# Decoder layer on one core: two of three low parts of the context activations on GpSimd

### What does this kernel compute?

```python
x = _layernorm(x + attention(x), axis=-1)            # 16 heads, 1024 x 128
x1 = einsum('eth,efh->etf', x, ctx); h = gelu(x1) * x1
x = _layernorm(x + einsum('etf,efh->eth', h, ctx))   # ctx: 6404 x 128, used three times
x = _layernorm(x + experts(x), axis=-1)              # 8 experts, grouped top 2
```

### What does the change do?

GpSimd makes the low part of block k where k % 3 is 1 or 2, VectorE where it is 0; before, odd and even k. The semaphores and their counts follow. With it 68 low parts are made by GpSimd and 34 by VectorE; the work itself is the same.

```diff
+def low_by_pool(k):
+    return k % 3 != 0
+
+def low_count(k):
+    return sum(1 for m in range(k + 1) if low_by_pool(m) == low_by_pool(k))
...
-        xa_low = (sem("xa_low_even"), sem("xa_low_odd"))
+        xa_low = (sem("xa_low_vector"), sem("xa_low_pool"))
...
             for k in range(XA):
-                if k % 2 == 1:
+                if low_by_pool(k):
                     rows = FR if k % XJ == FB else P
                     pool.wait_ge(xa_high, k + 1)
                     nc.gpsimd.tensor_tensor(hid_lo[0:rows, k % 4, :], hid[0:rows, k % 3, :],
...
-                pe.wait_ge(xa_low[k % 2], k // 2 + 1)
+                pe.wait_ge(xa_low[low_by_pool(k)], low_count(k))
...
                 if k >= 3:
-                    ve.wait_ge(xa_low[(k - 3) % 2], (k - 3) // 2 + 1)
+                    ve.wait_ge(xa_low[low_by_pool(k - 3)], low_count(k - 3))
                 V.tensor_tensor(hid[0:rows, k % 3, :], gelu[0:rows, k % 2, :], cross_bank(k)[0:rows, :], ALU.mult).then_inc(xa_hid, 1)
-                if k % 2 == 1:
+                if k and not low_by_pool(k - 1):
                     low(k - 1)
```

### Where does the old version spend its time?

The page is one execution under the profiler, slowest core; times in us unless marked ns, Lnnn a source line. Parts: engine busy times, 40 slices in busy tenths (PEclk is TensorE's granted clock), DMA queues, the critical chain, the costliest instruction groups (busy, mean ns, idle before and its releaser), DMA issues.

```text
span 450.2 us, 7833 instructions
## 1 busy us (share of the span) xinstructions
PE 429.6 (95%) x2915; PEld 277.0 (62%) x2915; DVE 355.5 (79%) x625; ACT 313.7 (70%) x571; POOL 155.2 (34%) x168
## 2 busy tenths in 40 slices
PE   8899999999999999999999999999989999999992
PEld 6453444444434344435877887787866868988882
DVE  5998887888999999245799777789799748678756
ACT  3638988888989898889668878877966852332220
POOL 5736035522683554002433444343433520000000
PEclk9999999999999999999999999999999999999997
DMA  7300000000000000003300300000000000000000
GB/s 271 102 1 0 3 2 1 1 1 2 0 1 1 1 2 1 1 1 95 95 0 0 95 1 1 1 0 2 1 0 1 0 0 3 1 0 1 24 1 23
DMA packets 6862, 8.37 MB, mean 19 GB/s; under 512 B 1572, under 2 KB 5160, under 8 KB 6824
## 3 DMA queue, kind: packets, MB, share of 16 engines
q1 hardware_dynamic: 6264, 7.61, 5.3%
q10 hardware_dynamic: 560, 0.26, 0.2%
HBM read 7.35 MB, written 0.52 MB: 17 GB/s over the span
## 4 chain that ended last, share of the span: by engine, by line
PE 75%; DVE 15%; ACT 5%; issue 4%; POOL 1%; POOLq 0%; DVEq 0%; ACTq 0%
PE psum L848 15%; PE psum L834 13%; PE psum L1031 6%; DVE hid L1304 4%; PE psum L929 3%; PE psum L1016 3%; PE psum L1018 3%; PE psum L1017 3%; PE psum L930 3%; PE psum L942 3%; PE psum L931 3%; PE psum L943 3%; PE psum L944 3%; DVE neg_max L1110 3%; PE psum L749 2%
## 5 line engine op out<-in xcount | busy, mean ns | idle before, releaser
L1110 DVE TENSOR_REDUCE neg_max<-psum 128x2 f32<-128x1024 f32 x128 | 149.2, 1220 | 16.4 <-PE psum L803 15.5
L636 ACT ACTIVATE probs<-psum 128x512 f32<-128x512 f32 x256 | 135.1, 597 | 18.1 <-PE psum L834 15.5
L550 POOL TENSOR_TENSOR hid_lo<-hid,hid_hi 128x512 fp32r<-128x512 f32 (+1 forms) x51 | 66.4, 1302 | 117.5 <-ACT hid_hi L650 117.5
L1304 DVE TENSOR_TENSOR hid<-gelu,psum 128x512 f32<-128x512 f32 (+1 forms) x102 | 69.4, 685 | 29.4 <-ACT gelu L666 25.0
L848 PE MATMUL psum<-probs,v_strip 128*32 128x256 f32 x1024 | 81.6, 391 | 2.1 <-ACT o_T L628 1.4
L650 ACT CAST hid_hi<-hid 128x512 fp32r<-128x512 f32 (+1 forms) x102 | 62.8, 616 | 17.1 <-DVE hid L1304 16.2
L666 ACT ACTIVATE gelu<-psum 128x512 f32<-128x512 f32 (+1 forms) x102 | 61.1, 599 | 18.2 <-PE psum L931 17.6
L834 PE MATMUL psum<-q_st,k_st 32*128 32x512 f32 x256 | 72.9, 495 | 0.4 <-ACT full L581 0.4
L834 PEld LDWEIGHTS psum<-q_st,k_st 32*128 32x128 f32 x256 | 32.2, 181 | 51.6 <-ACT probs L636 25.1
L803 PE MATMUL psum<-k_st,q_st 32*128 32x512 f32 x232 | 57.2, 494 | 0.7 <-DVE q_st L1100 0.5
L687 ACT ACTIVATE silu<-psum 128x512 f32<-128x512 f32 x32 | 19.0, 598 | 48.0 <-PE psum L1018 48.0
(11 more groups left out here) (163 smaller groups left out, 651.4 us busy)
## 6 DMA issues: line engine op xcount, KB each, us to landing
ctx_rows<-in_ctx SPq DMA_DIRECT2D x5, 640.0 KB, 8.9
w_rows<-in_L_ffn_w_weight SPq DMA_DIRECT2D x1, 1024.0 KB, 5.8
x_rows<-in_x SPq DMA_DIRECT2D x2, 256.0 KB, 4.2
out<-x_rows SPq DMA_DIRECT2D x2, 256.0 KB, 2.3
wqkv<-in_L_attn_qkv_w ACTq DMA_DIRECT2D x1, 192.0 KB, 3.5
bias_v<-in_L_attn_qkv_b ACTq DMA_DIRECT2D x1, 64.0 KB, 7.1
wproj<-in_L_attn_proj_w SPq DMA_DIRECT2D x1, 64.0 KB, 9.5
bias_p<-in_L_attn_proj_b SPq DMA_DIRECT2D x1, 64.0 KB, 9.8
```

The costliest lines, as they stand in the source:

```text
L550: nc.gpsimd.tensor_tensor(hid_lo[0:rows, k % 4, :], hid[0:rows, k % 3, :], hid_hi[0:rows, k % 4, :].bitcast(f32), ALU.subtract).then_inc(x ...
L636: nc.scalar.activation(probs[:, n % 2, hh, :], bank, ACT.Exp, scale=SCALE).then_inc(score_done, 1)
L1110: V.tensor_reduce(neg_max[:, u, kh, b, 2 * p:2 * (p + 1)], slot.rearrange("p (h k) -> p h k", h=2), axis=AX.X, op=ALU.max, negate=True).th ...
L1304: V.tensor_tensor(hid[0:rows, k % 3, :], gelu[0:rows, k % 2, :], cross_bank(k)[0:rows, :], ALU.mult).then_inc(xa_hid, 1)
```

### How fast was the old version?

| | before |
|---|---|
| time, median of 3 (lowest to highest) | 452.65 us (452.16 to 453.39) |
| profiled execution: time, span | 451.91 us, 450.2 us |
| busy: TensorE, VectorE, ScalarE, GpSimd | 95%, 79%, 70%, 34% |
| low parts by GpSimd (L550) | 51, 1302 ns each |
| low parts by VectorE (L1290) | 51, 692 ns each |
| products into `hid` by VectorE (L1304) | 102, 685 ns each |
| one matmul of `cross_sum` (L944), start to end | 396 ns; they overlap |

### What did the forecast say?

TensorE was taken to set the pace except where VectorE's norms and routing hold it up: about 2.3 us regained, less about 1.2 us of collisions and 0.5 us at the end, gave 0.6 us faster, 452.0 us, range 449.5 to 455.5.

### Faster or slower?

The edit cost 0.59% of the run time.

The kernel became slower: 455.55 us, median of six runs (453.97 to 456.44), against 452.50 us for the kernel before in the same rounds (451.88 to 453.39). The ratio is 1.0059, with a 95% interval of 1.0039 to 1.0079. The profiled execution of the change took 453.97 us (span 452.2 us), the fastest of the six; that of before took 451.91 us. So the two traces show 2.06 us of the loss.

The account below looks back on a forecast made before the run.

Parts of the forecast that it names:

- The place: Context stage: TensorE is held up only where VectorE carries layer norms and routing besides the products; elsewhere moved subtractions gain nothing.
- the most that could be won: TensorE's idle time: 3.2 us in three norm and routing stretches, plus about 0.8 us in the earlier norm.
- The mechanism of the loss: Norm and routing: a small VectorE product of two SBUF operands takes 1.21 us, not 0.23, when starting during a GpSimd subtraction.
- its count: Norm and routing chains: one or two more meetings with GpSimd subtractions, about 1 us each, about 1.2 us in all.
- The worse case: Back-to-back GpSimd subtractions hold up most norm and routing steps, four or five more meetings, about 456 us; slower had 0.29.
- The gain: Three norm and routing stretches, roughly 20 blocks: VectorE spared 3 subtractions of 0.69 us, about 2.3 us regained.
- The end: Last two low parts, both GpSimd's: the last finishes about 0.5 us later, on TensorE's path.

### Why was the prediction wrong?

**Measured outcome and main cause.** The change makes the kernel 3.05 us slower (455.55 against 452.50 us), where 0.6 us faster was forecast, because GpSimd's added subtractions hold up VectorE's small norm and routing operations, and TensorE waits behind them. With halves restored in the 32 blocks around the second norm and the routing the kernel took 452.50 us; with two of three in those blocks alone, 455.84 us. With GpSimd filling for 1.37 us in place of subtracting for 1.30 us, as busy but reading nothing, it took 447.02 us, and the routing's 128x16 and 128x64 products, which took up to 1.26 us, took 0.17 to 0.23 us.

**The place was right, the most that could be won was not.** The prediction said that TensorE is held up only where VectorE carries the norms and the routing, and put all there is to win at its idle time there, about 4 us. The place is borne out: between block 24 and the second norm, and behind the routing, no block moved against its neighbours by more than 0.02 us. The size is not: with GpSimd only filling, the second norm and the routing alone became 5.2 us shorter (1.38 and 3.78), where TensorE's idle time before was 3.4 us. Its matmuls overlap: in a run of them one of 0.39 us starts every 0.23 us. A wait breaks that overlap too, which idle time does not show; that this is the whole difference is inferred.

**The mechanism of the loss was right, its count was the step that failed.** The prediction allowed for one or two more meetings of VectorE with a GpSimd subtraction, 1 us each, 1.2 us in all. From 285 to 350 us of the two traces, VectorE operations of the norm and the routing that take 0.3 us or more over their undisturbed time went from 8 to 14, and the time above it from 6.6 to 12.0 us (durations of the groups, less those of the same form undisturbed). That is 5.4 us more held, against 8 low parts fewer in the same stretch, 5.7 us. What TensorE lost by it in the second norm and the routing is 2.17 us in the traces (0.75 and 1.42), after all that VectorE was spared there. The prediction counted by GpSimd's share of the time. In the routing step at 329 us its place decided: before, VectorE's own subtraction stood just ahead of the step, and three products ran before GpSimd's began or as it did (328.82 to 329.39 us). Now GpSimd subtracts from before the step's first product, twice in a row, and two products are held. The worse case that the prediction priced at about 456 us, four or five more meetings, is close to what came.

**The gain was mis-sized.** 2.3 us were to be regained (the three subtractions of 0.69 us that it names make 2.1 us); 0.5 us were, all of it in the first norm, where one meeting got shorter. The step of the iteration there, in the trace before and then in that of the change:

```profile
230.93 1.11 DVE L1155 SCALAR_TENSOR_TENSOR norm_s<-norm_s 128x4 f32<-128x4 f32 x1
```

```profile
230.34 0.52 DVE L1165 SCALAR_TENSOR_TENSOR norm_s<-norm_s 128x4 f32<-128x4 f32 x1
```

In the second norm and the routing the spared subtractions brought no net gain, as the holds took their place in the same chain from one product of `hid` to the next.

**The end was right.** 0.5 us were forecast for the last low part behind another of GpSimd's; it is 0.37 to 0.39 us in every kernel that has two of three at the end.

**A term was missing.** The traces show 2.06 us of the 3.05 us (-0.52 early, +0.75 norm, +1.42 routing, +0.39 end); about 1.0 us of the medians' difference is not in them. The prediction counted products of two SBUF operands alone; the norm's scaling of rows, with one, now takes 0.96 us longer, and TensorE stands for 1.72 us. In two of three profiles with that wait its granted clock then fell to 0.50 for a little over 3 us, which cost a further 1.6 us. The trace of the change has the wait and lacks the fall. If two of three executions had it, that would be about 1.0 us, an estimate from these three profiles. With halves restored in the norm alone the loss was 1.40 us (453.61 against 452.21), 1.65 us less than in the change, though the traces show only 0.75 us in the norm; that leaves 0.9 us that fit the fall. That it comes in most executions of the change is inferred, as only one of them was profiled. The mean clocks of the other five, 0.988 to 0.994 against 0.996, do not place it: they count the kernel's end too, and the trace before has 0.994 with a fall only behind 440 us.

The Trainium skill, in "SBUF — State Buffer", section "Who interferes with whom", says that a VectorE instruction with two SBUF inputs contends with a GpSimd instruction that reads SBUF and not with one that only writes, and calls the port pair that the two engines share an exclusive lock. The traces agree: VectorE's 128x64 product of 0.23 us became 1.26 us beside a subtraction and stayed at 0.23 us beside a fill, and the 128x256 step that breaks ties fell from 1.19 to 0.43 us with one operand in PSUM.

### What carries over to other kernels?

Before moving work from VectorE to GpSimd, see whether VectorE's operations with two SBUF operands run at the same time. Price each such operation in a dependent chain at the rest of GpSimd's instruction, as here, where 0.23 us became 1.26 us beside a subtraction of 1.30 us, and see in the timeline what runs just after the event that starts GpSimd. If the chain can't be moved, one operand in PSUM took an operation out of the way here (1.19 to 0.43 us). An engine's lower busy share (VectorE 355.5 to 350.6 us) is no gain when the waits fall into the stretch that sets the pace.

### What did the runs show beyond that?

- The kernel before pays for such meetings too: with GpSimd only filling in 32 blocks, and VectorE relieved as in the change, the kernel is 5.4 us faster than before, where with halves restored in them it is level with it.
- Single-operand operations can be held as well: the scaling of rows by 0.96 us in the change, and a 128x4 integer operation of the norm even by a fill (298.85 us of that trace: 0.55 us, 0.17 us undisturbed). A reduction and a reciprocal were not: 0.18 us each during a GpSimd subtraction (324.98 and 325.19 us of the change).
- The same wait of TensorE, 1.72 us, left the clock at 1.00 in one profile and was followed by 0.50 in two others. A wait of 1.89 us in the routing left it at 1.00 in the change and was followed by 0.50 in the kernel with halves in the norm.
